# Self-attention and a layer with adapters in one kernel: row pairs with Strassen's seven products, DMA transposes and energies in DRAM

### Which function is being tuned?

```python
def _L0_attn_ref(x, gamma):
    energy = jnp.einsum('bit,bjt->bij', x, x)
    energy_new = jnp.max(energy, axis=-1, keepdims=True) - energy
    attention = jax.nn.softmax(energy_new, axis=-1)
    out = jnp.einsum('bij,bjt->bit', attention, x)
    return gamma * out + x

def _L0_ffn_ref(x, weight, bias, lora_A, lora_B, lora_start_indices):
    y = jnp.einsum('bsd,od->bso', x, weight) + bias
    ...
    lo = jnp.einsum('bsr,bor->bso', jnp.einsum('bsd,brd->bsr', x, A), Bw) * LORA_SCALE
    ...
    return y + jnp.where(use_lora, lo, jnp.zeros((), dtype=y.dtype))

x = x + _layernorm(_L0_attn_ref(_layernorm(x, axis=-1), L0_attn_gamma), axis=-1)
x = x + _layernorm(_L0_ffn_ref(_layernorm(x, axis=-1), ...), axis=-1)
```

### What was edited?

The kernel now runs three phases for each batch. Phase one computes the 40 energy chunks column by column; each goes from PSUM through a small buffer to DRAM. Phase two takes pairs of row tiles: both rows of energies (with the mirrored blocks of the lower half) are loaded from DRAM, and the 2x2 arrangement of a row pair times the halves of x is multiplied with Strassen's seven products instead of eight: GpSimd adds or subtracts blocks of the exponentials, seven left operands and five new right operands are split into halves, and VectorE adds each product, scaled, to the one or two places of the result that it belongs to. Products 6 and 7 accumulate in PSUM onto 3 and 4. Phase three is the linear layer, 16 tiles in a row, whose input rows come back from DRAM. All large transposes are DMA transposes of the float16 halves, after the split, out of SBUF (x, left operands, rows of the linear layer) or DRAM (the weight). The adapter product stacks its three combinations of halves in 80 rows, so that one matmul does what three did. x's second reading, for the right operands, and a third, for the residual, come from DRAM. All DMAs are issued by one queue, in order.

```diff
-XS = 1024.0
+XS = 512.0
...
+    CHUNKS = [(c, j) for c in range(NT // 4) for j in range(4 * c, NT)]
...
+    ORDER = [(5, 2, 3, 4, 6, 7, 1)] * (NP - 1) + [(3, 4, 6, 7, 1, 5, 2)]
+    INTO = {5: ((0, 0, -1), (0, 1, 1)), 2: ((1, 0, 1), (1, 1, -1)), 3: ((0, 1, 1),), 6: ((1, 1, 1),),
+            4: ((1, 0, 1),), 7: ((0, 0, 1),), 1: ((0, 0, 1), (1, 1, 1))}
+    LEFT = {5: ((0, 0), ALU.add, (0, 1)), 2: ((1, 0), ALU.add, (1, 1)), 6: ((1, 0), ALU.subtract, (0, 0)),
+            7: ((0, 1), ALU.subtract, (1, 1)), 1: ((0, 0), ALU.add, (1, 1)), 3: ((0, 0), None, None), 4: ((1, 1), None, None)}
+    RIGHT = (6, 3, 7, 4, 1)
+    RIGHT_OF = {6: ((0, 0), ALU.add, (0, 1)), 7: ((1, 0), ALU.add, (1, 1)), 3: ((0, 1), ALU.subtract, (1, 1)),
+                4: ((1, 0), ALU.subtract, (0, 0)), 1: ((0, 0), ALU.add, (1, 1))}
...
+    ed = nc.dram_tensor("energies", (NB, NT, P, S), F32, kind="Internal").ap()
+    wd = nc.dram_tensor("weights", (NB, NK, P, 2 * D), F16, kind="Internal").ap()
+    x1d = nc.dram_tensor("x1_rows", (NB * NP, P, 2, D), F32, kind="Internal").ap()
...
+        ring = ctx.enter_context(nc.psum_tensor("ring", [P, 5 * BANK], F32))
+        ps_min = ctx.enter_context(nc.psum_tensor("ps_min", [P, 2 * BANK], F32))
+        ps_one = ctx.enter_context(nc.psum_tensor("ps_one", [P, BANK], F32))
...
+            def turn_x(b, t):
...
+                sp.dma_start_transpose(xt[:, t, :, :], xh[:, t, :, :, :].rearrange("p k v n -> p (k v n)")).then_inc(xt_dma[t % 4], DMA)
...
+            def store_energy(b, e):
+                c, j = CHUNKS[e]
+                n, g = min(4, j + 1 - 4 * c) * P, b * NE + e
+                sp.wait_ge(ev_done, number["E", b, e] + 1)
+                sp.dma_start(ed[b, j, :, c * BANK:c * BANK + n], e_out[:, g % 4, 0:n]).then_inc(e_dma[g % 4], DMA)
...
+            def load_strip(b, m):
+                if m == 0:
+                    sp.wait_ge(lora_ps, 2 * NK * (b + 1))
+                elif m == 1:
+                    sp.wait_ge(pr_done, number["E", b, NE - 1] + 1)
+                else:
+                    free_strip(b, m - 2)
+                wait_energies(sp, b, COLUMN[m // 2 + 1] - 1)
+                s = strip[m % 2]
+                for r in range(2):
+                    n = 2 * m + 1 + r
+                    sp.dma_start(s[:, r, 0:n, :].rearrange("p j n -> p (j n)"), ed[b, 2 * m + r, :, 0:n * P]).then_inc(s_dma[m % 2], DMA)
+                    if m < NP - 1:
+                        sp.dma_start(s[:, r, 2 * m + 2:NT, :], ed[b, 2 * m + 2:NT, :, (2 * m + r) * P:(2 * m + r + 1) * P]
+                                     .rearrange("j p n -> p j n")).then_inc(s_dma[m % 2], DMA)
+            def turn_left(h, m):
+                wait_low_left(sp, h)
...
+                n = 2 * m + 2
+                sp.dma_start_transpose(left_t[:, h % 3, 0:n, :], left_flat[:, h % 3, 0:n * P]).then_inc(lt_dma[h % 3], DMA)
...
+                sp.dma_start_transpose(wt[w // 4][:, w % 4, :, :], wd[b, w]).then_inc(wt_dma[w // 4], DMA)
...
-            def transpose_x(t, at):
-                pe.wait_ge(xs_done, at(xs_done, t + 1))
-                if t == HEAD:
-                    pe.wait_ge(y_evac, at(y_evac, 0))
-                elif t >= 2:
-                    pe.wait_ge(xtl_done, at(xtl_done, t - 1))
-                for k in range(NK):
-                    tr = nc.tensor.transpose(ps_xt[t][:, k * P:(k + 1) * P], xs[t % 2][:, k * P:(k + 1) * P], ident[:, :])
-                tr.then_inc(xt_t, 1)
...
-                def lora(q):
...
-                    product(ps_c[:, h * BANK:(h + 1) * BANK], [bt[:, u, w * P:(w + 1) * P] for u in range(2)],
-                            [a_split[:, u, h * NK // 2:(h + 1) * NK // 2, :] for u in range(2)], True, True).then_inc(lora_ps, 1)
...
-                def transpose_w(q):
-                    w, h = q // 2, q % 2
-                    pe.wait_ge(weff_done, at(weff_done, q + 1))
-                    for k in range(h * HT // 2, (h + 1) * HT // 2):
-                        tr = nc.tensor.transpose(ps_c[:, k * P:(k + 1) * P], w_stage[w % 2][:, k * P:(k + 1) * P], ident[:, :])
-                    tr.then_inc(wt_t, 1)
...
-                def transpose_p(i, h):
...
-                    for n, j in enumerate(js):
-                        tr = nc.tensor.transpose(ps_row(i, place + n, 1), energy[:, block(i, j), :], ident[:, :])
-                    tr.then_inc(pt_t, 1)
...
-                    for q in range(h * HT, (h + 1) * HT):
-                        j = NT - 1 - q if q < HT else q - HT
-                        for c in range(2):
-                            mm = product(ps_b[:, c * BANK:(c + 1) * BANK], [pt[:, u, q, :] for u in range(2)],
-                                         [z[:, j, c * BANK:(c + 1) * BANK] for z in (x_high, x_low)], q == 0, q == NT - 1)
...
-                def transpose_x2(i):
...
-                    for k in range(NK):
-                        tr = nc.tensor.transpose(ps_c[:, k * P:(k + 1) * P], att[:, k * P:(k + 1) * P], ident[:, :])
-                    tr.then_inc(x2t_t, 1)
...
+            def energy(b, e):
+                c, j = CHUNKS[e]
+                n = min(4, j + 1 - 4 * c)
+                ps = begin(("E", b, e))[:, 0:n * P]
+                if c == 0:
+                    pe.wait_ge(xt_dma[j % 4], DMA * ((b * NT + j) // 4 + 1))
+                for k in range(NK):
+                    mm = product(ps, [xt[:, j, 2 * k + u, :] for u in range(2)],
+                                 [xt[:, 4 * c:4 * c + n, 2 * k + u, :] for u in range(2)], k == 0, k == NK - 1)
+                mm.then_inc(pr_done, 1)
...
+            def lora(b, w):
...
+                    nc.tensor.matmul(ps_min[:, h * BANK:(h + 1) * BANK], b_st[0:KA, w * P:(w + 1) * P],
+                                     a_st[0:KA, h * BANK:(h + 1) * BANK], start=True, stop=True).then_inc(lora_ps, 1)
...
+            def right_of(k, n):
+                if k == 5:
+                    return [xh[:, 2 * n + 1, 4:8, v, :] for v in range(2)]
+                if k == 2:
+                    return [xh[:, 2 * n, 0:4, v, :] for v in range(2)]
+                if k == 3:
+                    return [xh[:, 2 * n, 4:8, v, :] for v in range(2)]
+                if k == 4:
+                    return [xh[:, 2 * n + 1, 0:4, v, :] for v in range(2)]
+                return [extra[:, n, KX[k], v, :] for v in range(2)]
+            def attend(b, m, k):
+                h = left_att(b, m, k)
+                ps = begin(("A", b, m, k))
+                pe.wait_ge(lt_dma[h % 3], DMA * (h // 3 + 1))
+                for n in range(NP):
+                    if m == 0 and k in RIGHT:
+                        pe.wait_ge(rl_done, 5 * (b * NP + n) + RIGHT.index(k) + 1)
+                    lhs = [left_t[:, h % 3, 2 * n + u, :] if n <= m else left[:, h % 3, n, u, :] for u in range(2)]
+                    mm = product(ps, lhs, right_of(k, n), n == 0 and k not in (6, 7), n == NP - 1, k in (6, 7))
+                mm.then_inc(pr_done, 1)
+            def feed_forward(b, i, c):
+                h = left_ffn(b, i)
+                ps = begin(("F", b, i, c))
+                pe.wait_ge(lt_dma[h % 3], DMA * (h // 3 + 1))
+                if i == 0:
+                    pe.wait_ge(wt_dma[c], DMA * (NK // 2) * (b + 1))
+                for k in range(NK):
+                    mm = product(ps, [left_t[:, h % 3, 2 * k + u, :] for u in range(2)],
+                                 [wt[c][:, :, 2 * k + u, :] for u in range(2)], k == 0, k == NK - 1)
+                mm.then_inc(pr_done, 1)
...
+            def add_product(b, m, s):
+                k = ORDER[m][s]
+                key = ("A", b, m, k)
+                dve.wait_ge(pr_done, number[key] + 1)
+                dve.wait_ge(acc_done, b * NT + 2 * m + 2)
+                dve.wait_ge(coef_done, b * NP + m + 1)
+                dve.wait_ge(ev_done, number[key])
+                for r, h, sign in INTO[k]:
+                    place = acc[:, m % 2, r, h * BANK:(h + 1) * BANK]
+                    c = coef[:, m % 2, 0 if sign > 0 else 1, r:r + 1]
+                    ins = nc.vector.scalar_tensor_tensor(place, bank(key), c, place, ALU.mult, ALU.add)
...
+            def high_left(h):
...
+                if h >= 3:
+                    act.wait_ge(pr_done, number[left_key[h - 3]] + 1)
...
+                nc.scalar.activation(left[:, h % 3, :, 0, :], source, ACT.Copy).then_inc(lh_done, 1)
...
+            def left_sum(h):
...
+                nc.gpsimd.tensor_tensor(tmp[:, u % 2, :, :], s[:, r0, q0:NT:2, :], s[:, r1, q1:NT:2, :], op).then_inc(sum_done, 1)
```

More of the change, by code:

```diff
@@ L46, in sandwich @@
     NK = D // P
-    HT = NT // 2
-    KR = NA * R
-    NSTART = starts.shape[0]
+    NP = NT // 2
     LAST = NB - 1
[L51 to L68, removed]
+    KA = 5 * R
@@ new lines, in sandwich @@
+    assert NB == 2 and D == 2 * BANK and weight.shape[0] == D and NT == 16 and starts.shape[0] == 4 and NA == 3 and R == 16
```

(186 more changed lines are left out.)

1574 lines of the change are left out of this document (816 added, 758 removed).

### Where does the old version spend its time?

The page is one execution under the profiler, slowest core; times in us unless marked ns, Lnnn a source line. Parts: engine busy times, 40 slices in busy tenths (PEclk is TensorE's granted clock), DMA queues, the critical chain, the costliest instruction groups (busy, mean ns, idle before and its releaser), DMA issues.

```text
span 1553.4 us, 18732 instructions
## 1 busy us (share of the span) xinstructions
PE 1511.0 (97%) x7716; PEld 763.4 (49%) x7716; DVE 708.0 (46%) x1212; ACT 456.0 (29%) x492; POOL 340.5 (22%) x486
## 2 busy tenths in 40 slices
PE   6999989999999999999999999999999999999996
PEld 4554544444544454544555554444444545445543
DVE  6432266654544443333453224766545544433323
ACT  5321023233323232222353110333232322223321
POOL 4322000221222221122352210012222212221221
PEclk9999989999999999999999999999999999999999
DMA  4200012011000001001131100310000110000010
GB/s 127 68 28 14 1 59 81 1 36 46 28 28 28 28 33 50 28 28 55 55 109 42 41 0 1 100 41 28 28 27 28 37 46 28 28 27 28 28 54 27
DMA packets 19813, 61.04 MB, mean 39 GB/s; under 512 B 5168, under 2 KB 5168, under 8 KB 19728
## 3 DMA queue, kind: packets, MB, share of 16 engines
q1 hardware_dynamic: 19728, 59.84, 11.4%
HBM read 43.06 MB, written 16.78 MB: 39 GB/s over the span
## 4 chain that ended last, share of the span: by engine, by line
PE 90%; DVE 6%; ACT 2%; POOL 1%; issue 1%; DMA 1%; POOLq 0%; DVEq 0%; ACTq 0%; SPq 0%
PE ps_b L380 41%; PE ps_c L380 21%; PE ps_a L380 21%; PE ps_a L489 2%; PE ps_c L535 2%; PE ps_c L445 1%; DVE bn L593 1%; DVE region L772 1%; PE ps_c L390 1%; PE ps_b L390 1%; DVE region L742 1%; DMA energy<-in_L_attn_x 1%; PE ps_a L498 1%; DVE col_min L690 0%; DVE energy L753 0%
## 5 line engine op out<-in xcount | busy, mean ns | idle before, releaser
L380 PE MATMUL ps_b<-x_high,region 128*128 128x512 f16 x2048 | 635.7, 380 | 2.5 <-DVE region L794 2.5
L380 PE MATMUL ps_b<-x_low,region 128*128 128x512 f16 x1024 | 389.4, 380 | 0.0
L380 PE MATMUL ps_c<-region 128*128 128x512 f16 (+1 forms) x1632 | 365.7, 381 | 7.4 <-DVE region L764 5.0
L380 PE MATMUL ps_a<-region 128*128 128x512 f16 (+3 forms) x1920 | 359.3, 348 | 1.5 <-DVE region L609 1.5
L380 PEld LDWEIGHTS ps_b<-x_high,region 128*128 128x128 f16 x2048 | 201.9, 99 | 246.0 <-issue 18.4
L380 PEld LDWEIGHTS ps_a<-region 128*128 128x128 f16 x1920 | 180.9, 98 | 171.6 <-DVE region L609 2.1
L1094 POOL TENSOR_SCALAR veps<-mv 128x1 f32<-128x1 f32 x128 | 24.6, 192 | 1063.6 <-DVE mv L599 1063.2
L380 PEld LDWEIGHTS ps_c<-region 128*128 128x128 f16 (+1 forms) x1632 | 157.2, 98 | 194.2 <-DVE region L764 5.9
L593 DVE BATCH_NORM_STATS2 bn<-region 128x6 f32<-128x512 f32 x192 | 123.7, 685 | 71.9 <-POOL region L1138 69.6
L380 PEld LDWEIGHTS ps_b<-x_low,region 128*128 128x128 f16 x1024 | 100.4, 98 | 107.8 <-issue 0.6
L617 DVE TENSOR_SCALAR_CACHE_REDUCE energy<-ps_a 128x512 f32<-128x512 f32 (+2 forms) x80 | 48.6, 608 | 191.7 <-PE ps_a L380 191.7
(11 more groups left out here) (104 smaller groups left out, 1133.1 us busy)
## 6 DMA issues: line engine op xcount, KB each, us to landing
energy<-in_L_attn_x SPq DMA_DIRECT2D x32, 512.0 KB, 3.5
region<-in_L_attn_x SPq DMA_DIRECT2D x32, 512.0 KB, 4.3
out_x<-region SPq DMA_DIRECT2D x32, 512.0 KB, 2.9
region<-in_L_ffn_weight SPq DMA_DIRECT2D x16, 512.0 KB, 3.6
bias_b<-in_L_ffn_bias SPq DMA_DIRECT2D x1, 512.0 KB, 6.7
region<-in_L_ffn_lora_A SPq DMA_DIRECT2D x2, 192.0 KB, 3.0
b_raw<-in_L_ffn_lora_B SPq DMA_DIRECT2D x3, 64.0 KB, 3.9
starts_i<-L_ffn_lora_start_indices SPq DMA_DIRECT2D x1, 0.8 KB, 5.8
```

Of the source, the lines that this page charges most:

```text
L380: mm = nc.tensor.matmul(ps, left[u], right[v], start=first and n == 0, stop=last and n == 2)
```

### What were the times without the change?

| | before |
|---|---|
| median of 3 runs (lowest to highest) | 1555.92 us (1554.72 to 1555.92) |
| the profiled execution's own time | 1555.22 us |
| its span in the profile | 1553.4 us |
| granted TensorE clock, mean | 0.993 of full speed |
| TensorE busy | 1511.0 us, 97% of the span, 7716 matmuls and transposes |
| VectorE busy | 708.0 us, 46% |
| ScalarE busy | 456.0 us, 29% |
| GpSimd busy | 340.5 us, 22% |
| moved by DMA | 61.04 MB, 39 GB/s over the span |

### Did it help?

Run time went up by 18.8%.

The changed kernel takes 1847.16 us (median of 4 runs, 1846.15 to 1849.21) against 1555.32 us in the same runs: ratio 1.188, 95% interval 1.186 to 1.190, so it is 19% slower. Its profiled span is 1845.4 us, at a mean granted clock of 0.894 (0.993 before).

A forecast was written before the change was run, and what follows sets the result against it. TensorE was taken to bound the kernel, busy 1511.0 of 1553.4 us. Savings of 83, 14 and 107 us sum to 204 us, giving 1349 us at unchanged idle time; with likely stalls 1355 us, range 1305 to 1460 us.

The forecast's parts named there:

- TensorE's own work: Whole kernel: fewer attention and adapter matmuls, small transposes and sums take 204 us off TensorE, which was busy 1511.0 us.
- seven products for eight: Attention: 1344 instead of 1536 matmuls per batch, 384 fewer in both batches, worth -83 us.
- the stacked adapter: Adapter product: needs 32 matmuls instead of 96, worth -14 us.
- the small transposes and sums: TensorE, counted from the loops: they fall from 1092 to 116, at 0.11 us each, worth -107 us.
- If idle time stays at about 42 us: Whole kernel: condition on TensorE's idle time under which the 204 us saving leads to 1349 us.
- the start and the phase changes: First energy matmul level or a few us later, some stalls at phase changes likely: 1355 us instead of 1349.
- one left operand alone: Attention: sum, two halves and DMA transpose of up to 512 KB fit in about two products, 10.4 us.
- The named risk, a slow DMA transpose: Energies, later row pairs, linear layer: 512 KB transposes take 12 us or more, not about 4; kernel about 1600 us.

### Why was the prediction wrong?

**The outcome and its cause.** 1355 us was forecast, in a range up to 1460, and 1847 us was measured. Of the 492 us between them, 378 are more idle time of TensorE and 113 its slow clock after idling. The cause is that TensorE is starved in every stage by chains of short steps through VectorE, ScalarE, GpSimd and the DMA queue, each of which works in a fixed order and waits inside it. Four edits to these chains together, with TensorE's matmuls unchanged, took 332 us off; by single edits this is shown for the linear layer and the energies, and for attention in part. TensorE idles for 420 of 1845 us (42 of 1553 before), and no other engine is busy for more than 48%.

**TensorE's own work: right.** The forecast took 204 us off TensorE (seven products for eight 83, the stacked adapter 14, DMA transposes 107), from 1511 to about 1307 us. Measured is 1425 us busy. Of that, 113 us are the clock, added up over the products in the trace: 57 full ones took up to 8.3 us where 5.34 is the time at the full clock, after TensorE had idled (a product of 24 matmuls after 5.39 us of idle took 7.98 us). 1425 - 113 = 1312 us. The arithmetic of the change is what it was taken for; the small transposes and sums fell to 144 and not to 116, worth 3 us.

**"If idle time stays at about 42 us": the step that failed.** The 42 us, with 6 us more for the start and the phase changes, were carried over from a kernel whose side work lay hidden behind TensorE, to one where all of that work was rearranged; measured are 420 us. The forecast checked one left operand alone (a sum, two halves, a transpose against the 10.4 us of two products) and found that it fits. It does, alone: by the means of the trace after 2.36 + 1.05 + 1.84 + 4.2 = 9.5 us. But the engines that make it also finish the last tile, measure, norm and prepare the next batch, in one order. In the linear layer of batch 0 such a loop takes about 19 us a tile where TensorE needs 10.4; the turn of it that was followed holds neither a matmul nor a DMA. With only the order of this work changed the kernel took 1775.6 us, and the linear layer of batch 1 ran at 10.4 us a tile with TensorE busy without a gap.

**Side work that the forecast did not price at all.** The right operands of the seven products have to be loaded again, normed, summed and split. With that left out the kernel took 1743.3 us, 104 us less: more than the 83 us that seven products save over eight. 42 of the 104 us are one wait of TensorE, for column minima that VectorE computes behind this work. Each adapter product waits until VectorE has added the one before to the weight, and that step stands in VectorE's queue behind the copy of the energy chunk that TensorE has just finished; with them moved two chunks later and nothing else changed, the kernel took 40 us less (1807.6 us).

**The named risk, a slow DMA transpose: wrong mechanism.** The forecast gave slower a chance of 0.13, and as the strongest way to it transposes of 12 us or more, near 1600 us. A transpose lands in 4.2 us in the median, like a plain load, so that the kernel did come out slower is no credit to this risk. Without the 144 transposes of left operands the kernel took 1763.5 us, and the linear layer of batch 0 still took 277.9 us (282.4 with them). What they do cost, 84 us, is mostly at the start of a row pair, where one lands after up to 11.6 us behind loads of energies and rows in the same queue; with the mirrored energy blocks not loaded from the third pair on the kernel took 1835.5 us, so that part of the loads explains only 12 us of it. What the other loads in front cost was not tried. The queue has a cost, but at the start of a pair and not at every tile.

**The clock.** The forecast had no term for the clock, which was 0.993 in the kernel before; it is 0.894 in the trace after, and 0.84 in the linear layer of batch 0, whose stalls come every tile. The Trainium skill, TensorE: Matmul & The Clock Gate, Part 1: The HAM clock gate, says that idling returns TensorE to half rate and sustained work to the full one; the trace agrees (7.98 us after a gap, 5.34 in the next product). Over the kernel each stall is so paid about one and a quarter times: beside 403 us of gaps over 1 us between products stand 113 us of slow products.

**What stays open.** Without left transposes, right operands, the early adapter products and with the new order the kernel took 1515.3 us, still 160 us above the forecast. Behind the start, TensorE's longest waits that are left are 38 us for VectorE's low halves in batch 0's linear layer, 33 us for its additions of products, and 26 and 15 us for the minima of rows and columns; they were not separated. In attention a batch still takes 345 us where its matmuls need 290. No run here combined only what keeps the result whole, so whether the design could beat 1555 us by ordering alone is not shown; the two changes that do keep it, the new order in the linear layer and the later adapter products, took 72 and 40 us off singly, and the kernel with all four, which leaves out needed work, is only 2.5% below the kernel before.

### What carries over to other kernels?

When a change takes work off the engine that is the limit, price what the other engines must now do in one turn of the loop: follow one tile around all queues in their program order and add up the steps, waits included. A stage takes at least the longer of the engine's work and that loop, and busy shares of 30 to 50% say nothing against a loop that is too long. When a wait names the last step before TensorE (here a DMA), take that step away alone before you believe it: here the next step took over the wait.

### What did the runs show of the hardware?

- A DMA transpose of 512 KB of float16 from SBUF to SBUF landed in 4.3 us while TensorE kept its full rate, and one every 10.4 us was no burden (100 us of the linear layer of batch 1, with the order of work changed). Behind other loads of the same queue the longest of the 144 took 11.6 us from issue to landing, one of 384 KB.
- VectorE's low half of an operand of 1024 floats a partition (two inputs and the output in SBUF) and a GpSimd pass over such a tile did not run at the same time. Alone, the VectorE pass took 1.21 to 1.23 us, in all 32 cases of the kernel after with no GpSimd instruction over 0.5 us beside it. Started while a GpSimd pass of over 2 us had at least 0.1 us to go, it ended 1.08 to 1.09 us after that pass, in all 33 cases, and in all 23 to 35 cases of each kernel of the experiments. The longest pass took 3.47 us and the mean of 80 was 1.84, which is 49 us more of VectorE's time than 80 passes alone. GpSimd waits likewise: 14 of the 32 passes of its residual sum took 3.33 to 3.44 us, each with such a VectorE pass beside it, and the others 2.34 to 2.37. GpSimd is busy twice as long in the new kernel (683 us to 341). What this is worth in the kernel's time was not tried. Two such passes behind a GpSimd pass and one alone, from the timeline of the kernel after:

```profile
530.65 2.35 POOL L1234 TENSOR_TENSOR temps<-region 128x1024 f32<-128x1024 f32 x1
531.91 2.17 DVE L823 TENSOR_TENSOR rings<-temps,rings 128x1024 f16<-128x1024 f32 x1 [3.91 <-ACT rings L1074]
...
534.22 2.35 POOL L1234 TENSOR_TENSOR temps<-region 128x1024 f32<-128x1024 f32 x1 [1.23 <-DVE rings L823]
534.66 2.98 DVE L823 TENSOR_TENSOR rings<-temps,rings 128x1024 f16<-128x1024 f32 x1
...
541.28 1.22 DVE L823 TENSOR_TENSOR rings<-temps,rings 128x1024 f16<-128x1024 f32 x1 [2.63 <-ACT rings L1074]
```
